# Unread TensorE products in the waits of a four-layer adaLN stack, and a first attention load of two sets

**Profiler page.** The page is one execution under the profiler, slowest core; times in us unless marked ns, Lnnn a source line. Parts: engine busy times, 40 slices in busy tenths (PEclk is TensorE's granted clock), DMA queues, the critical chain, the costliest instruction groups (busy, mean ns, idle before and its releaser), DMA issues.

```text
span 611.8 us, 8682 instructions; the slowest of 8 cores (602.0 to 611.8 us)
## 1 busy us (share of the span) xinstructions
PE 471.3 (77%) x3380; PEld 225.4 (37%) x3380; DVE 387.9 (63%) x785; ACT 242.0 (40%) x362; POOL 58.0 (9%) x100
## 2 busy tenths in 40 slices
PE   2932668657964688999998879999964678999984
PEld 2421424326523334343334454434432222333332
DVE  5899564563546769887731155546569498999603
ACT  3410224212021235675767221222222405888861
POOL 1021101020010110000000010000004000110100
PEclk9965579765988579999979669999987696999996
DMA  8400000921507840000000636100002757000000
GB/s 222 131 1 0 1 0 0 258 104 41 102 0 185 177 53 3 2 3 3 2 2 3 138 82 188 55 1 0 0 19 78 229 85 124 3 3 1 3 2 9
DMA packets 23919, 35.37 MB, mean 58 GB/s; under 512 B 2862, under 2 KB 16886, under 8 KB 23598
## 3 DMA queue, kind: packets, MB, share of 16 engines
q1 hardware_dynamic: 23878, 34.82, 23.6%
HBM read 27.39 MB, written 7.27 MB: 57 GB/s over the span
## 4 chain that ended last, share of the span: by engine, by line
PE 53%; DVE 22%; issue 8%; ACT 7%; DMA 5%; SPq 2%; POOL 2%; POOLq 0%; ACTq 0%; DVEq 0%
PE ps L688 9%; DVE mcol L1266 5%; PE ps L670 5%; PE ps L934 5%; PE ps L925 5%; PE ps L936 4%; ACT work L1088 4%; PE ps L645 4%; DMA kd<-work 2%; PE ps L700 2%; DVE stats L1327 2%; PE ps L884 2%; DMA ks<-kd 2%; DVE xn L1338 2%; PE ps L871 2%
## 5 line engine op out<-in xcount | busy, mean ns | idle before, releaser
L1266 DVE TENSOR_REDUCE mcol<-ps 128x2 f32<-128x1024 f32 (+3 forms) x160 | 164.1, 1061 | 41.8 <-PE ps L629 23.7
L1088 ACT ACTIVATE work<-ps 128x1024 f32<-128x1024 f32 (+3 forms) x160 | 141.4, 897 | 77.3 <-PE ps L629 41.3
L688 PE MATMUL ps<-work 128*32 128x256 f32 (+2 forms) x1216 | 94.2, 386 | 4.7 <-ACT xn L1070 4.5
L645 PE MATMUL ps<-ks,qs 48*128 48x512 bf16 (+4 forms) x320 | 61.8, 386 | 20.3 <-DMA ks<-kd 11.3
L670 PE MATMUL ps<-qs,ks 51*128 51x256 bf16 (+2 forms) x448 | 61.0, 317 | 4.0 <-DMA qs<-mpart 1.6
L1740 POOL TENSOR_TENSOR rstd<-var,mhalf 128x4 f32<-128x4 f32 (+1 forms) x21 | 21.7, 1033 | 266.3 <-DVE var L1333 220.1
L1606 DVE TENSOR_TENSOR work<-work,ps 128x512 f32<-128x512 f32 x32 | 21.9, 685 | 32.6 <-PE ps L936 29.4
L728 PE MATMUL ps<-ident,xn 128*128 128x128 f32 x72 | 19.2, 422 | 30.3 <-DVE xn L1338 29.8
L1210 ACT ACTIVATE work<-ps 128x512 f32<-128x512 f32 x32 | 18.9, 597 | 59.3 <-PE ps L934 59.3
L670 PEld LDWEIGHTS ps<-qs,ks 51*128 51x128 bf16 (+1 forms) x448 | 17.0, 95 | 64.4 <-issue 41.2
L629 PE MATMUL ps<-half 64*128 64x128 bf16 x512 | 39.6, 241 | 0.0
(11 more groups left out here) (256 smaller groups left out, 631.5 us busy)
## 6 DMA issues: line engine op xcount, KB each, us to landing
work<-gates SPq DMA_DIRECT2D x22, 256.0 KB, 6.6
work<-in_vpad SPq DMA_DIRECT2D x2, 2048.0 KB, 16.3
w<-in_w SPq DMA_DIRECT2D x1, 3072.0 KB, 22.4
kd<-work SPq DMA_DIRECT2D x6, 384.0 KB, 3.2
ks<-kd SPq DMA_DIRECT2D x6, 384.0 KB, 8.3
kd<-work SPq DMA_DIRECT2D x6, 256.0 KB, 3.4
ks<-kd SPq DMA_DIRECT2D x8, 192.0 KB, 4.7
work<-in_wmod SPq DMA_DIRECT2D x1, 1152.0 KB
```

The source lines that it names most:

```text
L645: last = pe.matmul(ps[:, 2 * a.buffer[use] + half, 0:keys], q_stack(a, qt // a.otiles)[rows, at, qt % a.otiles * P:(qt % a.otiles + 1) * P ...
L688: last = pe.matmul(ps[row:row + STRIP, AV_BANK, lo:hi], v[:, unit // a.maps, kt + j, sl], pslots[:, k % PSLOTS, sl % HALVES, j * a.qwidth ...
L1088: act.activation(pslots[:, k % PSLOTS, :, f:CH], ps[:, buffer:buffer + 2, f:CH], ACT.Exp).then_inc(s(n + "_exp"), 1)
L1266: dve.tensor_reduce(columns[:, i % 2, :, duo, qt % a.otiles, pc], ps[:, buffer:buffer + 2, 0:keys], AX.X, ALU.max).then_inc(s(n + "_mx"), 1)
```

**Starting point.**

| | before |
|---|---|
| median of 3 runs (lowest, highest) | 615.94 us (615.32, 617.57) |
| profiled execution: time, span of its slowest core | 613.61 us, 611.8 us |
| spans of the 8 cores | 602.0 to 611.8 us |
| TensorE, busy | 471.3 us (77%) |
| VectorE, busy | 387.9 us (63%) |
| ScalarE, busy | 242.0 us (40%) |
| GpSimd, busy | 58.0 us (9%) |
| granted TensorE clock, mean of the core | 0.846 |
| the chain that ended last, by engine | TensorE 53%, VectorE 22%, issue 8%, ScalarE 7%, DMA 5% |

**Task.**

```python
for layer in range(4):
    sa, ca, ga, sb, cb, gb = modulation(silu(c[layer]) @ wmod[layer])
    h = layernorm(x) * (1 + ca) + sa
    x = x + ga * attn[layer](h)
    h = layernorm(x) * (1 + cb) + sb
    x = x + gb * ffn[layer](h)
# attn: 0 RWKV recurrence (WKV), 1 retention scan with a layer norm and a gate,
#       2 causal softmax attention with ALiBi, 3 differential attention with rotary positions
# ffn:  0 layer norm, ternary weights, GELU, layer norm, ternary weights; 1 top-1 of 8 experts;
#       2 top-2 of 8 SwiGLU experts; 3 channel mix on a token and the one before it
```

**Modification.**

`idle` makes `count` products of the identity with itself, 128 x 128, into a PSUM bank that nobody reads until it has been written anew. It is called ahead of TensorE's waits: at eight layer norms, before the recurrence output's second chunk, before one hidden product of layer 0, before the gates' turn of layer 1, before the second attention's first pieces, before the wait for the rotated queries in layer 3, and before the last norm. The values' wait for the last parts at tile 2 is left out in the attention of layer 3, where an earlier wait for `rope_read` stands. The first load of the second attention now brings the rows of sets 0 and 1, the second load those of sets 2 and 3.

```diff
         def loaded(a, i):
             if a.causal:
-                return [("a2_ld0" if i == 0 else f"a2_ld{1 + a.sets[i][1]}", 64)]
+                return [("a2_ld0" if i < 2 else f"a2_ld{1 + a.sets[i][1]}", 64)]
@@ attention_transfers
                     if c == 0:
-                        load(0, 0, DUOS, c, tok(c), "a2_ld0")
-                        load(0, DUOS, a.duos, c, tok(c), "a2_ld1")
+                        load(0, 0, 2 * DUOS, c, tok(c), "a2_ld0")
+                        load(0, 2 * DUOS, a.duos, c, tok(c), "a2_ld1")
@@
+        def idle(pe, bank, count):
+            for _ in range(count):
+                pe.matmul(ps[:, bank, 0:P], ident[:], ident[:], start=True, stop=True)
@@ value_products
-                if t == 2:
+                if t == 2 and a.causal:
                     pe.wait_ge(s("att_rest"), a.after("rest") + part_units(a))
@@ attention_products
             pe.wait_ge(s("att_v"), a.after("v") + NT)
+            if a.causal:
+                idle(pe, 0, 14)
@@ the tensor program
+            LN_IDLE = {"b0": 14, "in0": 8, "a1": 10, "y1": 11, "b1": 15, "a2": 10, "b2": 14, "a3": 10}
+
             def layernorm(name):
                 n = LN[name]
+                idle(pe, 7, LN_IDLE.get(name, 0))
                 for c in range(NCH):
                     pe.wait_ge(s("ln_normed"), NCH * n + c + 1)
@@
             def out_a0(c, bank):
+                if c:
+                    idle(pe, 7, 27)
                 pe.wait_ge(s("wkv"), c + 1)
@@ hidden
                     n = TPC * c + t
+                    if n == 6:
+                        idle(pe, 7, 18)
                     if n >= 2:
                         pe.wait_ge(s("hid_read"), n - 1)
@@
             router(1, 0)
+            idle(pe, 7, 8)
             turn_gates(0)
@@
+            idle(pe, 0, 28)
             pe.wait_ge(s("rope_read"), ROPE_JOBS)
@@
+            idle(pe, 7, 13)
             pe.wait_ge(s("own_normed"), 1)
```

**After the run.** Change in run time: -1.5%.

The kernel with the change took 606.61 us, median of 5 runs (604.38 to 622.79), against 615.94 us before; the ratio is 0.9849, with a 95% interval of 0.9811 to 0.9886. It is faster by about 9.3 us. The prediction was 597 us, 19 us faster.

A forecast was written before the change was run, and what follows sets the result against it. The prediction took a chain alternating between VectorE and TensorE, with TensorE at half clock after waits, as the bound. Savings of 12 and 12 us, less 4 and 1, made 19 us: 597 us, range 588 to 607.

The forecast's parts named there:

- TensorE works at half clock after each wait: On the chain alternating between VectorE and TensorE: granted 0.50 (1.2 GHz) after waits such as 29.8 us before layer-norm turns.
- the place that the prediction took as its example: Output projection near 125 us: two products took 3.78 us at granted 0.50; one of that shape takes 0.86 at full clock.
- 12 for 13 large products: On the chain, some 13 products of 512 columns save about 0.9 us each, 12 us.
- 12 for small ones: Turns, routers, spreads, values and the tail, estimated from the same ratio as the 512-column products: another 12 us saved.
- 4 for what other engines swallow: 4 us taken off the saving for what later waits on VectorE, ScalarE and transfers swallow.
- 1 for the load: Second attention's load: same bytes through a chain of transfers; first maxima start later, second set's sooner; about 1 us lost.
- That costs nothing on the path and should hold the clock up: In TensorE's waits: 10 to 15 unread products take 2 to 3.3 us, ending before a wait of 3 to 4 us.
- the two terms of 12 us: Savings on the chain: 12 us for 512-column products, another 12 for turns, routers, spreads, values and the tail.
- The named way to a slower kernel: Clock not up when unread products begin, 0.43 us each; norms overrun 1 to 2 us; chance slower by over 0.5%: 0.04.

**Why the direction of the prediction was right and its size wrong.**

The main cause of the outcome is two things at once. Unread products that hold TensorE's clock up in its waits give a core about 14 to 16 us, and a limit of the granted clock to 0.81 on some cores takes most of it from the slowest one. In five executions of the change the cores with a mean clock of 0.90 or more ended at 593.0 us in the mean, the others at 604.6; the eight cores before averaged 607.7 in their profiled execution. The time is that of the slowest core, 606.61 us. A core is called free here if it was never held at 0.81, and limited if it was.

- The prediction said that TensorE works at half clock after each wait and that products in the waits keep the clock up. That holds in most places: layers 0 and 1 together took 154.7 us on a free core, where they had taken 166.9. With products of 32 x 32 weights in the same places the clock stayed at 0.50, and the kernel took 620.0 us against 615.5.
- It doesn't hold in the place that the prediction took as its example. The output products of layer 1 had taken 3.78 us and took 3.42 on that free core (3.39 to 3.55 on all six), which was granted 0.50 again from 120 to 122 us. Only the two limited cores had them in 2.55 us.
- It summed 19 us: 12 for 13 large products, 12 for small ones, less 4 for what other engines swallow and 1 for the load. With random operands in the unread products two of four executions had no limited core and took 596.2 and 599.2 us, against 615.5 before on that chip: 16 to 19 us. For a chip that grants the full clock the total was thus about right, but not by its terms. On the free core the products of 512 columns in layers 0 and 1 save some 5.2 us and not 12: 0.95 for the recurrence's second output product, 0.4 for the first six hidden products, 1.8 for the last two, 1.7 for query, key and value, 0.4 for the output; the four down products of a chunk took 3.70 us as before. The other 7 of the 12.2 us gained in the two layers weren't taken apart; four turning instructions of a norm, for one, took 0.66 us instead of 1.12.
- **The step that failed** is "That costs nothing on the path and should hold the clock up", and with it the two terms of 12 us, which were priced for the full clock on all eight cores. Nothing in the prediction let the clock end anywhere but at half or full. Cores 6 and 7 were granted 0.81 from about 113 to 272 us; an expert product took 1.05 us instead of 0.86 there, and layer 1 gave 2.3 of its 6.5 us. In the profiled execution a limited core needed about 4 us more for layer 1 than a free one, and over all profiled kernels that keep the products about 7 us more for the second attention (173.6 against 166.5 us in the mean). Together that is about the 11.6 us between 604.6 and 593.0. No rival of the prediction had a third level, or asked what eight cores at full clock at once would be granted. That 606.6 us still lies inside the range of 588 to 607 says nothing for it: the range wasn't drawn for this.
- The products from 105 to 195 us give the metric nothing: with them left out the kernel took 606.26 us, ratio 0.9834 (0.9809 to 0.9859), with all cores of the profiled execution at 1.00 from 150 to 170 us and from 230 to 300 us. On a free core they are worth about 5 us in layer 1 (60.2 to 60.4 us with them, 65.0 to 65.5 without); the slowest core loses about as much to the limit.
- The load was put at 1 us lost, as the same bytes go through the same chain. Alone it measured 1.0004 (0.9981 to 1.0027): no effect, and a term of the right order.
- A smaller miss is where products overran. The eight before the gates stood on the chain of a free core, 3.2 us for eight, 0.40 us each, and so near half clock; those before the last norm stood on it with 4.5 us for 13. On core 7 the ten at the norm of the second attention stood on it too, with 3.66 us; at the free core they took 2.40 and didn't. The attention of layer 3 gained nothing: 147.2 us in the mean of the eight cores before, 148.0 after.
- The named way to a slower kernel, 27 products taking 11.6 us in a wait of 8.9 and a time of 618 us, didn't come with the change. It is what the 32 x 32 products did: 11.65 us for the 27, and 620.0 us.

The Trainium skill, page "TensorE: Matmul & The Clock Gate", section "Seeing it yourself", tells of a peak-current limiter that sets a whole die to 13/16 of the clock, 81%, once three of its cores run dense products, as a third state. The level agrees with the 0.81 here. The reach doesn't: cores 6 and 7 were at 0.81 in stretches in which cores 4 and 5 of the same die were at 1.00. Nor does the condition: in the kernel before, TensorE was busy for 68.8 of the 70 us from 370 to 440 us on cores 0 and 4, and all eight cores were granted 1.00 there. That the limit comes from current is the page's; no run here shows it.

By the mean clocks the limit came in all 11 executions of the change, on two chips. The four without the products of 105 to 195 us show no pair of cores that falls behind in that way (0.882 to 0.910), and the one that was profiled had no stretch at 0.81. On one of the chips the kernel before had mean clocks as low as a limited core's in all 11 executions, without a trace that shows the level.

What stays open: what brings the limit on, why it takes two, four, six or all eight cores from one execution to the next, whether the operands of the unread products matter, and why the clock was at half again for the output products of layer 1.

**What to carry to other kernels.**

Filling TensorE's waits pays by the clock of what follows, so measure a product after the wait against the same product in a dense stretch; that ratio, summed over the chain, gave 19 us where a free core gained 14 to 16. Then look at each counted product after the change: here those of layer 1's output had kept half clock, 3.42 us against 3.78. For a time that is set by the slowest of eight cores, ask next what the chip grants when all of them are dense: list the clocks of all cores for every execution, and don't fill waits where a part of the kernel without the filling gives the same slowest core. Unread products must end before the wait even at half clock, or they stand on the chain.

**What the runs showed of the hardware.**

- A third granted level, 0.81, held for more than 150 us: a product of 512 columns took 1.05 us, against 0.86 at 1.00. It came to cores 0 and 1, 2 and 3, 4 and 5, or 6 and 7 together, at nearly one moment of their programs, and the neighbouring pair could be at 1.00. In one execution it began at 60 us on cores 0 and 1, at 120 on cores 4 to 7 and at 400 on cores 2 and 3.
- Eight dense cores need not be limited: the kernel before had all eight at 1.00 from 370 to 440 us, with TensorE busy 98% of the time on cores 0 and 4.
- Of two chips with the same kernel before, one never showed a core below a mean clock of 0.833 in 18 executions (615.52 us), the other showed cores at 0.814 or less in all 11 (620.83 us).
- With products of 32 x 32 weights in its waits TensorE was busy for 19.0 of the 20 us from 60 to 80 us, and core 4 was granted 0.50 from 40 to 80 us; with products of 128 x 128 weights in the same places core 4 was granted 0.79 from 40 to 60 us and 0.91 from 60 to 80.
